# Casting the up and gate weights into SBUF first, and writing the scratch copy back from there

## The edit

During the first feed-forward a slice is cast from HBM straight into its half of `WUG`, in an up part and a gate part, and ScalarE's queue stores each part to `scr_ug` from there. A cast waits until the matmuls of the slice two before have read that half and the store of that part has landed. `emit_cast_pair` and its six slices of lead go. The 16 up matmuls of a slice now all stand ahead of the 16 gate matmuls; they alternated before.

```diff
-            def emit_cast_pair(ic):
-                wb_up_tok[ic] = dma("gpsimd", QG, ... out=scr_ug[ic][:, 0:NDT * 128],
-                        in_=wupTr[:, :, ic * 128:(ic + 1) * 128]), [])
-                wb_ga_tok[ic] = dma("gpsimd", QG, ... out=scr_ug[ic][:, NDT * 128:2 * NDT * 128],
-                        in_=wgaTr[:, :, ic * 128:(ic + 1) * 128]), [])
             def upgate_loads(ic):
                 pp = ic % 2
                 slug = WUG[:, pp * 4096:(pp + 1) * 4096]
-                up_loaded[pp] = dma("sync", QS, ... out=slug, in_=scr_ug[ic]),
-                    [par_up_free[pp], wb_up_tok[ic], wb_ga_tok[ic]])
+                if do_prep:
+                    slu = WUG[:, pp * 4096:pp * 4096 + 2048]
+                    slg = WUG[:, pp * 4096 + 2048:(pp + 1) * 4096]
+                    up_loaded[pp] = dma("gpsimd", QG, ... out=slu, in_=wupTr[:, :, ic * 128:(ic + 1) * 128]),
+                        [par_up_free[pp], par_wbu[pp], t_gp if ic == 0 else None])
+                    wb_up_tok[ic] = dma("scalar", QA, ... out=scr_ug[ic][:, 0:NDT * 128], in_=slu),
+                        [up_loaded[pp]])
+                    par_wbu[pp] = wb_up_tok[ic]
+                    ga_loaded[pp] = dma("gpsimd", QG, ... out=slg, in_=wgaTr[:, :, ic * 128:(ic + 1) * 128]),
+                        [par_up_free[pp], par_wbg[pp]])
+                    wb_ga_tok[ic] = dma("scalar", QA, ... out=scr_ug[ic][:, NDT * 128:2 * NDT * 128], in_=slg),
+                        [ga_loaded[pp]])
+                    par_wbg[pp] = wb_ga_tok[ic]
+                else:
+                    up_loaded[pp] = dma("sync", QS, ... out=slug, in_=scr_ug[ic]), [...])
...
             for it in range(NIT + 2):
                 if it < 2:
+                    upgate_loads(it)
                     if do_prep and it == 0:
-                        for j in range(2):
-                            emit_cast_pair(j)
                         emit_fold_cast(0)
-                        for j in range(2, 6):
-                            emit_cast_pair(j)
-                    upgate_loads(it)
                     continue
...
                 if do_prep and ic % 4 == 3:
                     emit_fold_compute(ic // 4)
                     if ic // 4 + 1 < NDT:
                         emit_fold_cast(ic // 4 + 1)
-                if do_prep and ic + 6 < NIT:
-                    emit_cast_pair(ic + 6)
                 if it < NIT:
                     upgate_loads(it)
```

More of the change, by code:

```diff
@@ L375, in build_nc @@
         t_srep_free = p.tok(eV)
+        par_wbu = [None, None]
+        par_wbg = [None, None]
         par_up_free = [p.tok(ePE), p.tok(ePE)]
@@ L656, in upgate_loads @@
                 slug = WUG[:, pp * 4096:(pp + 1) * 4096]
[L657 to L660, removed]
-                    [par_up_free[pp], wb_up_tok[ic], wb_ga_tok[ic]])
-                ga_loaded[pp] = up_loaded[pp]
+                if do_prep:
+                    slu = WUG[:, pp * 4096:pp * 4096 + 2048]
+                    slg = WUG[:, pp * 4096 + 2048:(pp + 1) * 4096]
+                    up_loaded[pp] = dma(
+                        "gpsimd", QG,
+                        lambda e, slu=slu, ic=ic: e.dma_start(
+                            out=slu.rearrange("p (c i) -> p c i", c=NDT),
+                            in_=wupTr[:, :, ic * 128:(ic + 1) * 128]),
+                        [par_up_free[pp], par_wbu[pp],
+                         t_gp if ic == 0 else None])
+                    wb_up_tok[ic] = dma(
+                        "scalar", QA,
+                        lambda e, slu=slu, ic=ic: e.dma_start(
+                            out=scr_ug[ic][:, 0:NDT * 128], in_=slu),
+                        [up_loaded[pp]])
+                    par_wbu[pp] = wb_up_tok[ic]
+                    ga_loaded[pp] = dma(
+                        "gpsimd", QG,
+                        lambda e, slg=slg, ic=ic: e.dma_start(
+                            out=slg.rearrange("p (c i) -> p c i", c=NDT),
+                            in_=wgaTr[:, :, ic * 128:(ic + 1) * 128]),
+                        [par_up_free[pp], par_wbg[pp]])
+                    wb_ga_tok[ic] = dma(
+                        "scalar", QA,
+                        lambda e, slg=slg, ic=ic: e.dma_start(
+                            out=scr_ug[ic][:, NDT * 128:2 * NDT * 128], in_=slg),
+                        [ga_loaded[pp]])
+                    par_wbg[pp] = wb_ga_tok[ic]
+                else:
+                    up_loaded[pp] = dma(
+                        "sync", QS,
+                        lambda e, slug=slug, ic=ic: e.dma_start(
+                            out=slug, in_=scr_ug[ic]),
+                        [par_up_free[pp], wb_up_tok[ic], wb_ga_tok[ic],
+                         par_wbu[pp], par_wbg[pp]])
+                    ga_loaded[pp] = up_loaded[pp]
             t_upga = par_up_free[0]
@@ L688, in emit_ffn @@
                                 ps_free[bU]] if c2 == 0 else [])
+                for c2 in range(NDT):
                     p.st("tensor",
```

## What the kernel has to compute

```python
def ffn(x):                        # HIDDEN 2048, INTER 8192
    x = fwht(x * SU_ug) / 64
    up   = x @ W_up.T   * Wscale_up   * 64
    gate = x @ W_gate.T * Wscale_gate * 64
    x = silu(gate) * up
    x = fwht(x * SU_dp) / 64
    return x @ W_down.T * Wscale_dp * 64
x = x + 0.5 * ffn(layernorm(x))
x = x + mixer(layernorm(x))        # rank 64, 256 states
x = x + 0.5 * ffn(layernorm(x))    # the same weights
```

## Where the time went without the edit

| | before |
|---|---|
| median of 3 runs | 7611.49 us |
| the profiled execution | 7558.71 us |
| its span on the slowest core (core 3) | 7556.9 us |
| spans of the 8 cores | 7413.8 to 7556.9 us |
| TensorE matmuls busy | 5889.3 us, 78% |
| matmul of the up weights (L683), mean of 8192 | 388 ns |
| chain that ended last, whole span | PE 67%, DMA 22%, DVE 7% |
| of it, casts into `scr_ug` | gate 11%, up 6% |
| queue q0 (the DMAs that GpSimd issues) | 397728 packets, 100.97 MB, 17.6% of 16 engines' span |

### Profiler output for the unedited kernel

The page is one execution under the profiler, slowest core; times in us unless marked ns, Lnnn a source line. Parts: engine busy times, 40 slices in busy tenths (PEclk is TensorE's granted clock), DMA queues, the critical chain, the costliest instruction groups (busy, mean ns, idle before and its releaser), DMA issues.

```text
span 7556.9 us, 68556 instructions; the slowest of 8 cores (7413.8 to 7556.9 us)
## 1 busy us (share of the span) xinstructions
PE 5889.3 (78%) x25736; PEld 2551.8 (34%) x25736; DVE 1727.3 (23%) x3686; ACT 600.7 (8%) x908; POOL 332.8 (4%) x210
## 2 busy tenths in 40 slices
PE   2543444435959996999599969996899889977999
PEld 1111111112424442444244424442344334433444
DVE  2433444424051102110511021104210121023100
ACT  0000000000011001000110001001000000001000
POOL 2011111100000000000000000000000000000000
PEclk7766666667979998999799979998999999988999
DMA  8799999985314433443144434441344434422444
GB/s 87 105 123 118 131 131 122 117 106 114 134 56 151 162 146 117 155 162 145 39 151 154 158 111 151 151 156 67 123 154 158 146 123 154 158 100 88 152 156 150
DMA packets 511474, 978.59 MB, mean 129 GB/s; under 512 B 410742, under 2 KB 410742, under 8 KB 427126
## 3 DMA queue, kind: packets, MB, share of 16 engines
q1 hardware_dynamic: 111128, 839.70, 31.5%
q0 software_dynamic: 397728, 100.97, 17.6%
q10 hardware_dynamic: 2304, 33.56, 1.5%
HBM read 1024.79 MB, written 117.44 MB: 151 GB/s over the span
## 4 chain that ended last, share of the span: by engine, by line
PE 67%; DMA 22%; DVE 7%; issue 2%; another core or an unknown queue 1%; ACT 1%; POOL 0%; DVEq 0%; SPq 0%; ACTq 0%; POOLq 0%
PE P L751 24%; PE P L683 20%; PE P L690 20%; DMA scr_ug<-wgaT 11%; DMA scr_ug<-wupT 6%; DMA X<-uT 2%; DVE FW L625 2%; DMA WUG<-scr_ug 1%; DVE WD L434 1%; DVE LN L625 1%; DVE FW L800 1%; DVE X L831 1%; DVE X L826 1%; DMA outT<-X 0%
## 5 line engine op out<-in xcount | busy, mean ns | idle before, releaser
L683 PE MATMUL P<-FW,WUG 128*128 128x512 bf16 x8192 | 3176.8, 388 | 726.6 <-DVE FW L625 233.3
L690 PE MATMUL P<-FW,WUG 128*128 128x512 bf16 x8192 | 3171.1, 387 | 0.0
L751 PE MATMUL P<-G,WD 128*128 128x512 bf16 x8192 | 1778.5, 380 | 64.4 <-DMA WD<-scr_dn 50.3
L683 PEld LDWEIGHTS P<-FW,WUG 128*128 128x128 bf16 x8192 | 816.2, 100 | 1752.6 <-issue 831.7
L690 PEld LDWEIGHTS P<-FW,WUG 128*128 128x128 bf16 x8192 | 814.4, 99 | 1010.1 <-issue 75.1
L751 PEld LDWEIGHTS P<-G,WD 128*128 128x128 bf16 x8192 | 803.2, 98 | 1039.7 <-issue 80.0
L707 DVE SCALAR_TENSOR_TENSOR G<-P,WSCU,SIL 128x512 bf16<-128x512 f32 x512 | 384.3, 751 | 3266.3 <-ACT SIL L700 3266.3
L700 ACT ACTIVATE SIL<-P,WSCG 128x512 bf16<-128x512 f32 x512 | 351.8, 687 | 3747.8 <-PE P L690 3165.0
L434 DVE TENSOR_TENSOR WD<-WD 128x128 bf16<-128x128 bf16 (+5 forms) x2016 | 556.5, 352 | 18.4 <-DVE WD L434 14.2
L760 DVE SCALAR_TENSOR_TENSOR X<-P,WSC,X 128x512 f32<-128x512 f32 x128 | 96.1, 750 | 1671.7 <-PE P L751 1671.7
L396 PE MATMUL P<-WD,H128B 128*128 128x512 bf16 x256 | 137.3, 587 | 421.1 <-DMA WD<-wdnT 369.1
(11 more groups left out here) (88 smaller groups left out, 966.6 us busy)
## 6 DMA issues: line engine op xcount, KB each, us to landing
WUG<-scr_ug SPq DMA_DIRECT2D x512, 1024.0 KB, 4.9
WD<-scr_dn SPq DMA_DIRECT2D x128, 2048.0 KB, 7.9
scr_ug<-wupT POOLq DMA_DIRECT2D x64, 512.0 KB, 28.1
scr_ug<-wgaT POOLq DMA_DIRECT2D x64, 512.0 KB, 27.6
WD<-wdnT POOLq DMA_DIRECT2D x16, 2048.0 KB, 52.3
scr_dn<-WD ACTq DMA_DIRECT2D x16, 2048.0 KB, 21.6
X<-uT SPq DMA_DIRECT2D x64, 256.0 KB, 4.2
outT<-X SPq DMA_DIRECT2D x4, 4096.0 KB
```

The lines of the kernel that those rows point to most:

```text
L683: lambda e, bU=bU, slu=slu, c2=c2: e.matmul(PS[bU][:, :], slu[:, c2 * 128:(c2 + 1) * 128], FW[:, c2 * TC:(c2 + 1) * TC], start=(c2 == 0), ...
L690: lambda e, bG=bG, slg=slg, c2=c2: e.matmul(PS[bG][:, :], slg[:, c2 * 128:(c2 + 1) * 128], FW[:, c2 * TC:(c2 + 1) * TC], start=(c2 == 0), ...
L751: lambda e, b=b, sld=sld, c=c: e.matmul(PS[b][:, :], sld[:, c * 128:(c + 1) * 128], G[:, c * TC:(c + 1) * TC], start=(c == 0), stop=(c == ...
```

## Expected

The prediction took DMA engines, 91% busy, to set the first feed-forward's pace; periods of 151.4 us instead of 102.4 us add 735 us over 15, plus some 15 us at the start, giving 8310 us (8080 to 8500 us).

## Timing with the edit

New time over old: 1.0545, so slower.

The change makes the kernel slower: 1.0545 times the time of before, 95% interval 1.044 to 1.0649. Runs with the changed kernel take 7958.2, 7985.2 and 8001.5 us; five with the kernel before 7505.4 to 7611.5 us. A program on all eight cores runs at times with the cores of one or both dies at a lower granted clock (near 0.75 instead of 0.86 to 0.88 of full speed); such runs are left out, and where only a profile with such a die was to be had, the text names the cores it reads.

A forecast was written before the change was run, and what follows sets the result against it.

The forecast's parts named there:

- The direction and the mechanism: First feed-forward: without the six-slice lead, overlapping casts and fold add up, 49 us more per period, 735 us over 15.
- The fold's own price: First feed-forward, each period: from the landing of the fold's cast to the end of its adds, 48.8 us.
- The price of the casts: First feed-forward, each period: fold's cast alone 34.2 us, four slices at 17.1 us each, 68.4 us together.
- the forecast's 151.4 us: First feed-forward: predicted period of four slices and one fold, casts plus fold in sequence, instead of 102.4 us.
- The rival of the prediction: First feed-forward: cheaper casts keep the period near 102 us, kernel about 7600 us; chance 0.06 for within 2%.
- The start: Start of the first feed-forward: two slices rather than six cast before the first matmul, some 15 us added.
- ScalarE's part: First feed-forward: fold's copies on ScalarE stand behind store issues waiting for the next slice's casts; no separate size.
- The rest: Seven later feed-forwards stay as they are, as alternating or grouped matmuls stream the same columns; no transfer saving worth counting.

## Looking back

### Why the prediction was right, and which terms were off

- **The direction and the mechanism were right, the size too large.** The forecast was that without the lead of six slices the casts and the fold of a period (four slices and one fold), which overlapped, would stand one after the other, for some 735 us over 15 periods, and so 8080 to 8500 us in all. The 7958 to 8002 us measured lie below that, because the casts were priced too high. The main cause of the slowdown is that GpSimd's cast for the next fold, which waits for VectorE's adds, stands ahead of the casts of the next four slices. GpSimd waited 181.9 us for those adds before and 935.6 us after; in one period no cast was issued for 61 us and the DMA engines' share fell from 0.92 to 0.09. With that cast moved behind three slices and the fold's store moved to SyncE's queue the kernel took 7471 us instead of 7985, all of the loss; with the cast moved alone it took 7748 us, and in two other runs the slowest of four cores at a granted clock of 0.875 or more took 7624 and 7627 us; with the fold's store moved alone the period stayed at 126.4 us (128.5 with the change); and the kernel before with only its lead cut from six slices to two took 8447.8 us. The Trainium skill says in "DMA: Bandwidth & Descriptors", section "Anatomy of one DMA — SWDGE (gpsimd) path", that a semaphore wait of a DMA happens on the issuing sequencer and not in the DMA engines; the trace agrees, as GpSimd issues nothing behind the waiting cast for those 61 us.
- **The fold's own price, 48.8 us from the landing of the last cast to the end of the adds, was right.** After the change one period on the slowest core has 49.3 us, from the issue of the store right behind that landing (949.40 us) to the end of the adds (998.68 us). Leaving out 25.7 us of its passes took 22.2 us off the mean period.
- **The price of the casts was too high: the largest error.** The forecast's "the fold's cast alone, 34.2 us; four slices ... 68.4 us together" makes 102.6 us per period. Measured on the slowest core, 133.1 - 48.8 = 84.3 us, so 18.3 x 15 = 274 us of the forecast did not come. By the forecast's own price 17.1 us of these are a slice that the last period doesn't have: only slices 61 to 63 are left to cast in it. The 34.2 us was one cast at the end of the stage before the change, taken as a fixed price. It isn't one: after the change the period of that core falls from 163 us (fold 0 to 1) to 117 us (fold 13 to 14), with the same instructions.
- **What makes it fall is, by the traces, the other cores, and the neighbouring core above all.** Each core's times run from the start of its own span; that all start together is taken for granted here. Fold 0 ends on all eight cores between 239.0 and 253.4 us, so they cast together and fold together, and the first period (137 to 163 us) is near the forecast's 151.4 us. Fold 15 ends between 2052.5 and 2248.2 us: the cores have drifted apart, and one's casts run in another's folds. On core 4 the cast queue moved 12291 / 51 = 241 packets per us at 852 to 903 us, when six of the eight cores had a DMA share above 0.9, its neighbour core 5 (0.94) among them, and 24720 / 70 = 353 per us at 2030 to 2100 us, when two had and core 5 was at 0.39. These are the queue's rows of the two windows of core 4 (packets, MB, share of 16 engines):

```profile
q0 software_dynamic: 12291, 3.14, 80.4%
...
q0 software_dynamic: 24720, 6.29, 104.2%
```

  The number of casting cores alone doesn't set this rate. The 34.2 us of the forecast was read where only cores 2 and 3 still cast (1738 to 1773 us before the change), and core 3's queue moved 8208 / 34.2 = 240 packets per us, as slow as with six cores casting: it was the price of a cast beside a casting neighbour. The rows of that window on core 2, then on core 3:

```profile
q0 software_dynamic: 8208, 2.10, 77.1%
...
q0 software_dynamic: 8208, 2.10, 76.3%
```

  With the change, over 250 to 2250 us and all cores, cut into stretches of 5 us, a cast queue with packets in a stretch and in both beside it moved on average 433 per us where the neighbour's queue moved none (0 and 1, 2 and 3, 4 and 5, 6 and 7 taken as neighbours), and 296 elsewhere. The rival of the prediction, that casts with fewer in flight on all cores would need little over half of 34.2 us per 2 MB and leave a period near 102 us, was thus right in part: in the first periods not at all, and the last one with four slices (fold 13 to 14) still took 117 us. No run varied the number of casting cores by itself, so this reading rests on the traces alone.
- **The start was wrong in sign.** The prediction added 15 us for it, since fewer slices are cast ahead of the first matmul; the last add of fold 0 came 33.6 us earlier (251.2 instead of 284.8 us, each on the slowest core), not later; why was not tested. Together: 8310 - 274 - (15 + 33.6) = 7987 us, where 7985 us was measured. The corrections are read from that same execution, so this closes the account and tests nothing.
- **ScalarE's part was seen and given no price of its own.** That the fold's copies stand behind store issues that wait for the next slice's cast was named. Moving the slice stores to SyncE gave back 12.9 us of the mean period (128.5 to 115.6 us) and some 250 us in one run. That gain overlaps with the one of the fold's cast: with that cast and the fold's store moved and the slice stores left in place all of the loss was gone.
- **The rest stayed as forecast.** A later feed-forward's up and gate part takes 448.3 us before and 448.1 us after, so grouping the matmuls costs and brings nothing there. That the change reads 67 MB less from HBM bought nothing that shows.

### What to carry to other kernels

An engine that issues DMAs in program order is a queue with a head: a transfer that waits for a computation belongs behind the transfers that are ready, or it needs enough of them ahead of it to last through the wait. So before removing a prefetch distance, look for what in the same issue order waits for another engine, and sum that wait and the transfers instead of taking the longer of the two. A transfer's price read while another core moved data beside it doesn't hold where the cores take turns: here a cast queue moved 240 packets per us in the one case and 353 in the other.

### What the runs showed of the hardware that was not expected

- Casting DMAs of different cores slow each other, by the traces, and neighbouring cores most: the same period of work took core 4 163 us while the cores ran in step and 117 us once they had drifted apart by up to 196 us, and a busy cast queue moved 296 packets per us while the neighbour's moved too and 433 while it stood still. The drift came by itself, from a spread of 14 us at fold 0.
- One wait can hide behind another for the same event: moving the fold's cast alone turned GpSimd's 935.6 us for the adds into 597.7 us for a slice store that stood, on ScalarE, behind a store waiting for the same adds.
- The changed kernel with the fold's cast and store moved was 1.4% faster than the kernel before on the same chip (7471.5 against 7580.0 us, two runs each), with nearly the same mean period (98.1 against 98.4 us). By the profiles most of it lies in the slowest core: fold 15 ends on the eight cores between 1700.8 and 1740.1 us, where the kernel before has 1688.4 to 1821.5 us. Why the cores stay closer together was not tried.
